# Channel attention pipelined over two sequences, time attention over all four token tiles at once, with layer norm and weight scaling moved into the stages' own blocks

**Profile.** How to read it: one execution, slowest core, us unless ns; L and a number is a source line. 1 busy time by engine, 2 the same in 40 slices (tenths; PEclk the granted TensorE clock), 3 DMA queues, 4 the chain that set the end, 5 groups by cost and what they waited for, 6 DMA issues and landing times. The chain is left out here.

```text
span 4422.8 us, 163253 instructions
## 1 busy us (share of the span) xinstructions
PE 4047.5 (92%) x70368; PEld 2719.7 (61%) x70368; DVE 3022.9 (68%) x4958; ACT 2664.0 (60%) x4712; POOL 2177.5 (49%) x1276
## 2 busy tenths in 40 slices
PE   7999599999999999999559999999999999977949
PEld 4555366666666666666336666666666666666736
DVE  5666577777777777777357777777777777654444
ACT  4555366676666666676236766666666766633423
POOL 0000176666666666665037666666666666421303
PEclk9999799999999999999669999999999999997959
DMA  1000144433443343443024433433444434200000
GB/s 44 20 20 17 56 106 108 112 104 104 109 112 102 104 111 102 110 107 86 7 63 112 111 100 106 111 102 105 109 102 109 107 101 116 64 6 3 1 3 11
DMA packets 234224, 352.16 MB, mean 80 GB/s; under 512 B 35776, under 2 KB 116272, under 8 KB 227376
## 3 DMA queue, kind: packets, MB, share of 16 engines
q1 hardware_dynamic: 233520, 341.82, 29.1%
HBM read 139.30 MB, written 1.05 MB: 32 GB/s over the span
## 5 line engine op out<-in xcount | busy, mean ns | idle before, releaser
L399 POOL TENSOR_TENSOR ffn_qk<-ffn_cos_part,ffn_sin_part 128x1024 f32<-128x1024 f32 x384 | 904.2, 2355 | 346.3 <-DVE ffn_sin_part L450 346.3
L405 POOL TENSOR_TENSOR ffn_qk<-ffn_qk,ffn_norms 128x1024 f32<-128x1024 f32 x384 | 730.6, 1903 | 316.8 <-ACT ffn_norms L560 308.9
L445 DVE TENSOR_TENSOR ffn_cos_part<-ffn_ps_f,all_table 128x1024 f32<-128x1024 f32 x384 | 470.0, 1224 | 532.0 <-ACT ffn_squares L549 532.0
L637 PE MATMUL ffn_ps_f<-ffn_w_qk,ffn_R 128*128 128x512 f32 x1536 | 752.8, 613 | 22.7 <-POOL ffn_places L392 11.4
L412 POOL TENSOR_TENSOR ffn_probs<-ffn_probs,ffn_inv_sum 128x1024 f32<-128x1024 f32 x192 | 365.3, 1903 | 458.0 <-DVE ffn_inv_sum L487 458.0
L549 ACT ACTIVATE ffn_squares<-ffn_ps_f 128x512 f32<-128x512 f32 x768 | 451.4, 598 | 104.1 <-PE ffn_ps_f L637 103.5
L450 DVE TENSOR_TENSOR ffn_sin_part<-ffn_ps_f,all_table 128x512 f32<-128x512 f32 x768 | 490.4, 680 | 0.0
L685 PEld LDWEIGHTS ffn_ps_t<-ffn_probsT,ffn_values 64*64 64x64 f32 x24576 | 376.5, 135 | 146.1 <-issue 104.9
L457 DVE TENSOR_REDUCE ffn_sum_sq<-ffn_squares 128x16 f32<-128x1024 f32 x384 | 463.6, 1207 | 0.0
L647 PEld LDWEIGHTS ffn_ps_t<-all_ident,ffn_qk 128*128 128x128 f32 x3072 | 350.6, 141 | 145.4 <-issue 142.2
L647 PE MATMUL ffn_ps_t<-all_ident,ffn_qk 128*128 128x128 f32 x3072 | 399.7, 273 | 29.3 <-ACT ffn_oT L574 24.5
(11 more groups left out here) (358 smaller groups left out, 6724.2 us busy)
## 6 DMA issues: line engine op xcount, KB each, us to landing
ffn_values<-ffn_v_rows SPq DMA_DIRECT2D x1248, 128.0 KB, 2.4
ffn_w_qk<-in_Wqkv SPq DMA_DIRECT2D x48, 1024.0 KB, 5.4
ffn_values<-ffn_v_rows SPq DMA_DIRECT2D x576, 64.0 KB, 2.0
ffn_w_v<-in_Wqkv SPq DMA_DIRECT2D x48, 512.0 KB, 6.0
ffn_w_o<-in_Wo SPq DMA_DIRECT2D x48, 512.0 KB, 4.8
ffn_w<-in_W SPq DMA_DIRECT2D x48, 341.0 KB
attn_a_w_pair<-in_a_qkv SPq DMA_DIRECT2D x32, 192.0 KB, 2.4
ffn_w<-in_W SPq DMA_DIRECT2D x48, 128.0 KB
```

What stands on the lines that cost most here:

```text
L399: pool.tensor_tensor(qk[:, g, :], cos_part[:, :], sin_part[:, :], ALU.add).then_inc(summed, 1)
L405: pool.tensor_tensor(view, view, norms[:, g, :].unsqueeze(2).to_broadcast([P, HEADS, DH]), ALU.mult).then_inc(qk_ready, 1)
L445: dve.tensor_tensor(cos_part[:, :].rearrange("p (h e) -> p h e", e=DH), ps_f[:, :].rearrange("p (h e) -> p h e", e=DH), cos, ALU.mult)
L637: pe.matmul(ps_f[:, 512 * (c % 2):512 * (c % 2) + 512], R[:, s % B, P * k:P * k + P], w_qk[:, s % 2, 512 * c:512 * c + 512], start=True, s ...
```

**Timings so far.**

| What | Value |
|---|---|
| time, median of three runs | 4433.54 us (4429.82 to 4437.67) |
| time of the profiled execution | 4424.48 us |
| its span | 4422.8 us, mean granted TensorE clock 0.958 |
| busy over the span | PE 92%, DVE 68%, ACT 60%, POOL 49% |
| channel attention: first VectorE instruction of its norm, first projection, start of the last addition to X | 2135.18, 2159.64, 2241.77 us |
| first VectorE instruction of the next stage | 2244.38 us |
| time attention: first VectorE instruction of its norm, first projection, end of the last addition to X | 4205.44, 4226.04, 4273.34 us |
| last expert stage: first VectorE instruction of its norm | 4275.03 us |

**Reference program.**

```python
def _layernorm(x, axis=-1, eps=1e-05):
    m = jnp.mean(x, axis=axis, keepdims=True)
    v = jnp.var(x, axis=axis, keepdims=True)
    return (x - m) / jnp.sqrt(v + eps)

# third stage, channel attention: B, S, E = 4, 512, 128; 16 heads of 8 channels
def mp_normalize(x, axis):
    red = int(np.prod([x.shape[a] for a in axis])) if isinstance(axis, (list, tuple)) else x.shape[axis]
    w = jnp.sqrt(jnp.sum(jnp.square(x.astype(jnp.float32)), axis=axis, keepdims=True))
    w = EPS + w / np.sqrt(red)
    return x / w.astype(x.dtype)
def mp_linear(x, w, gain):
    fan_in = w.shape[1]
    wn = mp_normalize(w.astype(jnp.float32), axis=(1,)) * (gain / np.sqrt(fan_in))
    return jnp.einsum('bse,oe->bso', x, wn.astype(x.dtype))
...
q = mp_normalize(q, axis=(3,))
k = mp_normalize(k, axis=(3,))
scores = jnp.einsum('bnsh,bnsk->bnhk', q, k / np.sqrt(S))
attn = jax.nn.softmax(scores, axis=3)
o = jnp.einsum('bnhk,bnsk->bnsh', attn, v)
o = o.transpose(0, 2, 1, 3).reshape(B, S, E)
out = mp_linear(o, w_o, gain)
t = attn_balance
return (res * (1.0 - t) + out * t) / np.sqrt((1 - t) ** 2 + t ** 2)

# seventh stage, time attention: the leading axis (4) is time
hp = jnp.tanh(jnp.einsum('sbh,hk->sbk', inputs, W))
scores = jnp.einsum('sbk,k->sb', hp, proj)
t_idx = jnp.arange(T_)
mask = t_idx[None, :] < t_idx[:, None]
logits = jnp.where(mask[:, :, None], scores[None, :, :], neg)
attn = jax.nn.softmax(logits, axis=1)
context = jnp.einsum('tsb,sbh->tbh', attn, inputs)
cat = jnp.concatenate([inputs, context], axis=-1)
out = jnp.tanh(jnp.einsum('tbc,hc->tbh', cat, concat_w) + concat_b)
out = out.at[:2].set(inputs[:2])

x = x + _L0_attn_a_ref(_layernorm(x), ...)
x = x + _L0_ffn_ref(_layernorm(x), ...)
x = x + _L0_attn_b_ref(_layernorm(x), ...)      # channel attention
x = x + _L0_ffn_ref(_layernorm(x), ...)
x = x + _L1_attn_a_ref(_layernorm(x), ...)
x = x + _L1_ffn_ref(_layernorm(x), ...)
x = x + _L1_attn_b_ref(_layernorm(x), ...)      # time attention
x = x + _L1_ffn_ref(_layernorm(x), ...)
```

**Modification.** The norm and the transposes of both stages move into the stage's own block, through Normed, whose inner functions become methods so that other work can stand between them. In channel attention the scaling of the weights stands among them; square roots become Ln and Exp with a factor of 0.5; a step of the main loop now holds the front of sequence n (projections, root mean squares) and the back of sequence n - 1 (logits to output), and the division by the softmax sum goes into the copy of o. In time attention all four token tiles of a time are taken by one instruction, part of the contexts and the first two additions to X go to GpSimd, and the shares of a time are tensor operands that are broadcast over the channels. The separate norm block of both stages is left out. Most of the removed lines stand in the listing above and are not repeated in the diff.

```diff
@@ class Normed @@
-    def vector(self, dve):
-        def measure(b):
...
-        def centre(b):
...
+    def moments_of(self, dve, b):
...
+    def centre(self, dve, b):
...
     def vector(self, dve):
+        self.moments_of(dve, 0)
         for b in range(1, B):
+            self.moments_of(dve, b)
+            self.centre(dve, b - 1)
+        self.centre(dve, B - 1)
...
+    def factors(self, act, b):
...
+    def copy(self, act, b):
...
@@ def channel_attention @@
-        transpose_stream(nc, tag + "_turn", Y, YT, ident)
-        normalized_weights(nc, tag + "_w", wT, ident, dram)
...
+        vT = new.sb("vT", [P, 2, S])
...
+        ps_x = [new.ps(f"ps_x{n}", [P, 512]) for n in range(2)]
+        normed = Normed(nc, new, X, Y, ident, [ps_x[0], ps_x[1], ps_g, ps_v],
+                        lambda b: [(YT[:, TPB * b:TPB * b + TPB, :].rearrange("p j t -> p (j t)"), slice(0, P))])
...
+        @block.sync
+        def _(sp):
+            sp.dma_start(w[:, :, :], dram["b_w"].rearrange("n o e -> o n e")).then_inc(w_loaded, 16)
+            sp.dma_start(gain[:, :], dram["b_gain"].partition_broadcast(P)).then_inc(w_loaded, 16)
         @block.gpsimd
         def _(pool):
             block_diagonal(pool, block_mask[:, :, :], HD_B, made, 0.0, NEG)
+            pool.memset(tiny[:, :], 1e-19).then_inc(made, 1)
         @block.vector
         def _(dve):
+            def weight_factors():
+                dve.wait_ge(w_rooted, 1)
+                dve.tensor_scalar(norm[:, :], norm[:, :], MP_EPS, None, ALU.add).then_inc(w_chain, 1)
+                dve.wait_ge(w_chain, 1)
+                dve.reciprocal(norm[:, :], norm[:, :]).then_inc(w_chain, 1)
+                dve.wait_ge(w_chain, 2)
+                dve.tensor_scalar(factor[:, :], norm[:, :], gain[:, 0:1], float(1.0 / np.sqrt(D)), ALU.mult,
+                                  ALU.mult).then_inc(w_chain, 1)
+            def sum_squares(b):
+                dve.wait_ge(squared, 2 * b + 2)
+                wait(dve, logged, b)
+                dve.tensor_reduce(ss[:, :], sq[:, :].rearrange("p (g e) -> p g e", e=HD_B), AX.X, ALU.add).then_inc(summed, 1)
+            def normalize(b):
                 dve.wait_ge(rooted, b + 1)
+                dve.tensor_scalar(rms[:, :], rms[:, :], MP_EPS, None, ALU.add).then_inc(offset, 1)
                 dve.wait_ge(offset, b + 1)
+                dve.reciprocal(rms[:, :], rms[:, :]).then_inc(inverted, 1)
                 dve.wait_ge(inverted, b + 1)
+                wait(dve, g_full, b)
                 for bank in range(2):
                     g = GROUPS // 2
                     dve.tensor_tensor(qk[:, 2 * bank:2 * bank + 2, :, :].rearrange("p j w (h e) -> p (j w h) e", e=HD_B),
                                       ps_qk[:, 2 * bank:2 * bank + 2, :, :].rearrange("p j w (h e) -> p (j w h) e", e=HD_B),
+                                      rms[:, g * bank:g * bank + g].unsqueeze(2).to_broadcast([P, g, HD_B]),
                                       ALU.mult).then_inc(qk_ready, 1)
+            def stream(b):
+                return X[:, 5 * b + 1:5 * b + 5, :], Y[:, 5 * b + 1:5 * b + 5, :]
+            def logits_and_max(b):
                 dve.wait_ge(g_full, b + 1)
                 dve.scalar_tensor_tensor(out=logits[:, :], in0=ps_g[:, 0:D], scalar=SCALE,
                                          in1=block_mask[:, :, :].rearrange("p n k -> p (n k)"), op0=ALU.mult,
                                          op1=ALU.add).then_inc(masked, 1)
                 dve.wait_ge(masked, b + 1)
                 dve.tensor_reduce(neg_max[:, :], logits[:, :], AX.X, ALU.max, negate=True).then_inc(max_ready, 1)
+            normed.moments_of(dve, 0)
+            for b in range(1, B):
+                normed.moments_of(dve, b)
+                normed.centre(dve, b - 1)
+            weight_factors()
+            normed.centre(dve, B - 1)
+            dve.wait_ge(made, 3)
+            for n in range(B + 1):
+                a = n - 1
+                if a >= 0:
+                    logits_and_max(a)
+                if n < B:
+                    xs, ys = stream(n)
+                    dve.scalar_tensor_tensor(out=xs, in0=ys, scalar=MIX, in1=xs, op0=ALU.mult, op1=ALU.add).then_inc(kept, 1)
+                if a >= 0:
+                    dve.wait_ge(exp_ready, a + 1)
+                    wait(dve, o_ready, a)
+                    dve.reciprocal(inv_sum[:, :], row_sum[:, :]).then_inc(sum_inverted, 1)
+                if n < B:
+                    sum_squares(n)
+                    normalize(n)
+                if a >= 0:
+                    xs, ys = stream(a)
+                    dve.wait_ge(out_full, a + 1)
+                    dve.wait_ge(kept, a + 1)
+                    dve.scalar_tensor_tensor(out=xs, in0=ps_out[:, :, :], scalar=MIX, in1=xs, op0=ALU.mult,
+                                             op1=ALU.add).then_inc(x_added, 1)
         @block.scalar
         def _(act):
+            normed.factors(act, 0)
+            normed.factors(act, 1)
+            act.wait_ge(w_loaded, 32)
+            for i in range(4):
+                act.activation(w_sq[:, i, :], w[:, i, :], ACT.Square, accum_out=norm[:, i:i + 1]).then_inc(w_summed, 1)
+            act.wait_ge(w_summed, 4)
+            act.wait_ge(made, 4)
+            act.activation(norm[:, :], norm[:, :], ACT.Ln, scale=1.0 / D, bias=tiny[:, 0:1]).then_inc(w_logged, 1)
+            act.wait_ge(w_logged, 1)
+            act.activation(norm[:, :], norm[:, :], ACT.Exp, scale=0.5).then_inc(w_rooted, 1)
+            for b in range(2, B):
+                normed.factors(act, b)
+                normed.copy(act, b - 2)
+            normed.copy(act, B - 2)
+            act.wait_ge(w_chain, 3)
+            for i in range(4):
+                act.activation(w_scaled[:, i, :], w[:, i, :], ACT.Copy, scale=factor[:, i:i + 1]).then_inc(w_scale_ready, 1)
+            normed.copy(act, B - 1)
+            act.wait_ge(w_turned, 1)
+            act.activation(wT[:, :, :].rearrange("p n o -> p (n o)"), ps_o[:, :], ACT.Copy).then_inc(w_ready, 1)
+            for n in range(B + 1):
+                a = n - 1
+                if a >= 0:
+                    act.wait_ge(max_ready, a + 1)
+                    wait(act, pT_full, a)
+                    wait(act, sum_inverted, a)
+                    act.activation(probs[:, :], logits[:, :], ACT.Exp, bias=neg_max[:, 0:1],
+                                   accum_out=row_sum[:, 0:1]).then_inc(exp_ready, 1)
+                if n < B:
+                    act.wait_ge(qk_full, n + 1)
+                    wait(act, summed, n)
+                    for bank in range(2):
+                        act.activation(sq[:, 512 * bank:512 * bank + 512],
+                                       ps_qk[:, 2 * bank:2 * bank + 2, :, :].rearrange("p j w d -> p (j w d)"),
+                                       ACT.Square).then_inc(squared, 1)
+                    act.wait_ge(summed, n + 1)
+                    wait(act, qk_ready, 2 * n)
+                    act.activation(rms[:, :], ss[:, :], ACT.Ln, scale=1.0 / HD_B, bias=tiny[:, 0:1]).then_inc(logged, 1)
+                    act.wait_ge(logged, n + 1)
+                    act.activation(rms[:, :], rms[:, :], ACT.Exp, scale=0.5).then_inc(rooted, 1)
+                if a >= 0:
+                    act.wait_ge(pT_full, a + 1)
+                    wait(act, o_full, a)
+                    act.activation(probsT[:, :], ps_g[:, 0:D], ACT.Copy).then_inc(pT_ready, 1)
+                if n < B:
+                    act.wait_ge(v_full, n + 1)
+                    wait(act, o_full, n - 1)
+                    act.activation(vT[:, n % 2, :], ps_v[:, :], ACT.Copy).then_inc(v_ready, 1)
+                if a >= 0:
+                    act.wait_ge(o_full, a + 1)
+                    act.wait_ge(sum_inverted, a + 1)
+                    wait(act, out_full, a)
+                    act.activation(oT[:, :], ps_o[:, :], ACT.Copy, scale=inv_sum[:, 0:1]).then_inc(o_ready, 1)
         @block.tensor
         def _(pe):
+            normed.tensor(pe)
+            pe.wait_ge(w_scale_ready, 4)
+            for i in range(4):
+                last = pe.transpose(ps_o[:, P * i:P * i + P], w_scaled[:, i, :], ident[:, :])
+            last.then_inc(w_turned, 1)
+            pe.wait_ge(w_ready, 1)
+            pe.wait_ge(normed.copied, B)
+            for n in range(B + 1):
+                a = n - 1
+                if a >= 0:
+                    pe.wait_ge(qk_ready, 2 * a + 2)
+                    wait(pe, pT_ready, a)
+                    for j in range(TPB):
+                        last = pe.matmul(ps_g[:, 0:D], qk[:, j, 0, :], qk[:, j, 1, :], start=(j == 0),
+                                         stop=(j == TPB - 1))
+                    last.then_inc(g_full, 1)
+                if n < B:
+                    for j in range(TPB):
+                        last = pe.matmul(ps_qk[:, j, :, :].rearrange("p w d -> p (w d)"), YT[:, TPB * n + j, :],
```

(168 more changed lines are left out.)

213 lines of the change are left out of this document (27 added, 186 removed).

**Predicted.** The prediction took chains, not bandwidth, to bound the two stages. Savings of 11 us (norm and weights), 25 (pipelining), 24 (time attention) and about 1 (table load) made 61: 4433.5 - 61 = 4372 us, range 4352 to 4396.

**After the run.** Run time went down by 1.7%.

| | before | after |
|---|---|---|
| median | 4435.34 us (4 runs, 4429.82 to 4437.67) | 4356.27 us (4 runs, 4353.99 to 4371.36) |
| ratio after to before | | 0.9831, 95% interval 0.9806 to 0.9855 |
| channel attention, its first VectorE instruction to the next stage's | 109.20 us | 67.54 us |
| time attention, likewise | 69.59 us | 42.78 us |
| feed-forward stage behind channel attention | 1634.71 us | 1631.78 us |

The kernel became 79 us faster; the interval of the ratio means 64 to 86 us. The profiled execution of after took 4371.36 us, the longest of its four, so what follows is read from stages and not from the two spans.

The account below looks back on a forecast made before the run.

Parts of the forecast that it names:

- Norm, transposes and weights in the block of channel attention: Channel attention's start: weights load under the moments in one block, first projection after 13.5 us instead of 24.5, 11 us saved.
- Overlap of the sequences: Channel attention's main loop: one sequence's back runs with the next one's front, 58 us instead of 82.8, 25 us saved.
- pipelining: The prediction's word for its channel attention loop term: steps of 9, three of 13 and 10 us, 25 us saved.
- Time attention: Whole time attention stage: norm in the block and a shorter chain, 44 us against 67.9, 24 us saved.
- The terms behind the norm: Time attention after its 15.7 us norm: projections, VectorE passes, transposes and outputs, softmax steps and five more passes, about 28 us.
- such a stretch, threefold: Shared GpSimd and VectorE passes take three times as long; part of the way to a slower kernel, at about 4445 us.
- The price of 0.27 us: Time attention: time taken for each of 24 projection records and forty transpose and output records.
- Table load of the next norm: Next stage's norm: one ScalarE table load ahead of it may fall, about 1 us saved.
- the forecast's slowest case: Sequences stay unoverlapped, all ten Ln/Exp pairs reload tables, shared passes stretch threefold: about 4445 us; slower had chance 0.02.

**Why the prediction was right, and where its terms were off.**

The prediction was 4372 us with a range of 4352 to 4396 and faster by 61 us; the kernel took 4356.27 us, 79 us less (64 to 86 by the interval). **The main cause of the outcome is that two serial stages became shorter chains: channel attention went from 109.2 to 67.5 us and time attention from 69.6 to 42.8 us, 68.5 us together.** With channel attention alone changed its stage took 64.1 us and time attention 69.7; with time attention alone changed its stage took 43.0 us and channel attention 109.4. The savings are each stage's own.

- **Norm, transposes and weights in the block of channel attention: right, 11 us forecast, 11.4 measured.** The first projection comes 13.0 us after the first instruction of the stage where it was 24.5, since the load of the weights and their scaling run under the moments. The forecast was 13.5.
- **Overlap of the sequences: right in kind, its size off.** It was put at 58 us for the loop (a first step of 9, three of 13, a last of 10) and took 53.1 (9.6, then 13.3, 11.1 and 10.8, then 8.3). The steps were sized with products as long as in the loop before; in the fuller loop the granted clock of the stage was 0.68 and not 0.56, and the same projection took 3.62, 2.38 and 1.95 us in the three full steps, at 0.50, 0.79 and 0.97. The forecast named this and took only 1 us of a step for it. It also read TensorE before as idle whenever ScalarE or VectorE works, which is not quite so: VectorE's first addition to X, 0.68 us, ran beside the o product.
- **The loop's saving is not all overlap.** With the sequences one after another again, and all else as changed, the loop took 72.9 us. Overlap is worth 19.9 of the 29.7 us; 9.9 come from a shorter chain in each sequence: Square waits for q and k and no longer for v, the next projection waits neither for a copy of YT nor for the addition to X. The forecast's sum holds these in its steps but calls all of it pipelining. The 19.9 us are not idle time alone: TensorE's busy time for the loop's records is 7.7 us less with overlap (36.4 against 44.1), at a granted clock of 0.68 for the stage instead of 0.60. No run holds the clock fixed, so what the overlap would give at one clock stays open.
- **Time attention: close in total by luck, as errors cancel.** From the first instruction to the end of the last addition 44 us were forecast and 41.3 measured. The terms behind the norm, as priced, make about 30 us and not the 28 that the forecast used. The five VectorE passes for contexts, sized at 0.69 us from passes without a neighbour, took 1.53 to 1.75 us beside GpSimd; with all eight on VectorE alone they took 0.69 us each, 5.3 us in all, and the stage 39.9 us. The forecast named such a stretch, threefold, only as a way to a slower kernel and put nothing of it into its sum; it came to 2.2 to 2.5 times. Against that, the 24 projection records took 4.97 us and not 6.5, and the 32 records of the output products 4.7 and not 8.6. The price of 0.27 us was the mean of six records with the end of the last one. In the long rows here one record follows another every 0.21 us at a granted clock of 0.50 (most of the projections), and every 0.11 us at 1.00 (the output products after their first 1.9 us).
- **Table load of the next norm: right in size, one load forecast and two gone.** In the norm behind channel attention Ln and Exp each had a load of 1.28 us; the first ran under the moments, the second lay between Ln and Exp in the chain. Both are gone, and that stage took 1630.5 to 1632.6 us in the four profiles with the changed channel attention, 1634.1 and 1634.7 in the two without.
- **79 us measured and some 71 in the stages.** The remaining 8 us are inside the interval, and no run shows them as a gain that lasts: the kernel before took 4435.34 us in the set of runs behind the 79 us and 4428.4 us in a second set. Beside the second, the changed kernel with all context passes on VectorE took 4355.14 us in one execution, 73 us less, and its two stages had lost 71.2. The stages that were not changed sum to 4232.8 to 4248.3 us over six profiles, lowest in the kernel before. Window attention alone took 185.4 to 186.2 us at granted clocks of 0.88 to 0.90 and 193.0 to 194.8 at 0.81 to 0.84, in kernels with the same code for it.

In time attention's contexts GpSimd's first pass, which started 0.03 us ahead of VectorE's, took 1.04 us, its next two 1.49 and 1.59. An estimate from these, 0.69 us for a VectorE pass alone and 1.04 for GpSimd's first, makes 1.73 us for one of each in turn, about what the trace shows for one VectorE pass (1.53 to 1.75). The Trainium skill, SBUF — State Buffer, "Who interferes with whom", says that a VectorE instruction with two SBUF inputs contends with a GpSimd instruction that reads SBUF, through a port pair that one of them holds at a time. By that rule the two engines take turns, and the traces agree in direction: five VectorE passes in 8.0 us beside GpSimd, eight in 5.3 us without it. That they take turns by whole passes is not shown: GpSimd's two additions to X took 2.50 us with VectorE idle, and five VectorE and five GpSimd passes one after another would make about 9.1 us (3.45 + 3.12 + 2.50), where the trace has them done in 8.0.

No table load stands in channel attention after the change (nine pairs of Ln and Exp; the forecast's slowest case had ten that reload), while in time attention each of the four Ln and four Exp of the norm has a load of 1.28 us ahead of it; that stage follows an expert stage, and channel attention a feed-forward stage that loads the set natural_log_exp_and_others by hand. The Trainium skill, ScalarE: Activation LUTs, "Table sets: the hidden batching unit", names one set that holds both functions; the trace of channel attention agrees, with nine pairs of Ln and Exp and four further Exp on no load in 67.5 us. The loads lie in time attention's chain: its norm is done 15.7 us after the first instruction, while the same four copies in channel attention are done after 11.6 us, with the weights' scaling among them. So some 4 us may be left there for a set loaded by hand, an estimate that no run tested.

**What to carry to other kernels.**

Where no engine of a stage is full, count the waits of one item's chain and let the next item's work fill them. Read apart what the overlap gives and what a shorter chain gives (19.9 and 9.9 us here), since the second needs no second set of buffers. Merge blocks so that loads and scaling of weights run under the norm (11.4 us here). Moving part of a VectorE chain to GpSimd can lengthen it, as here, where both read SBUF for two operands: price the passes beside each other (1.53 to 1.75 us), not alone (0.69 us).

**What the runs showed of the hardware that was not expected.**

The fuller loop of channel attention also ran at a higher TensorE clock. The same projection of one sequence fell from 3.62 to 1.95 us, towards half, within three steps of the overlapped loop, as the granted clock in it went from 0.50 (the lower of the two levels, 1.2 GHz) to 0.97 (nearly all at the higher, 2.4 GHz); without overlap the fourth sequence's still took 2.85 us at 0.66. And a stage with unchanged code, window attention, differed by 9 us between single executions of six kernels that share it, with its granted clock (0.81 to 0.90). That is a third of what time attention saved: a gain of that size is read from the stage's window, not from the kernel's time alone.
